# Two dense blocks fewer and two tails more in the first of three aggregations

**Profile.** One profiled execution on the slowest core, in us unless ns is written; L12 is line 12 of the kernel. 1 busy time (PEld: TensorE's weight loads), 2 busy tenths in 40 slices (PEclk: granted clock), 3 DMA queues, 4 the chain that ended last, 5 costly groups with the idle time before them and its releaser, 6 DMA issues.

```text
span 4435.7 us, 74727 instructions
## 1 busy us (share of the span) xinstructions
PE 3567.5 (80%) x26412; PEld 2898.1 (65%) x26412; DVE 2776.2 (63%) x7631; ACT 2163.5 (49%) x4235; POOL 2521.9 (57%) x2533
## 2 busy tenths in 40 slices
PE   0057777887888887788779999999998888888888
PEld 0045444554555554455459888999997888888887
DVE  4588656765656665566645766677664555655655
ACT  1323344444445444444436666677764444444444
POOL 7315645655554655555526666666664666666664
PEclk9999888998899999898889999999998999999999
DMA  6253233443443444444366676767777666666664
GB/s 174 58 125 93 85 108 100 126 120 118 117 122 112 129 118 118 120 120 122 107 224 216 219 231 215 233 220 236 235 228 250 204 203 193 209 205 210 210 205 153
DMA packets 521514, 731.27 MB, mean 165 GB/s; under 512 B 68718, under 2 KB 459603, under 8 KB 520635
## 3 DMA queue, kind: packets, MB, share of 16 engines
q1 hardware_dynamic: 347010, 406.66, 28.1%
q0 software_dynamic: 116048, 284.86, 22.4%
q10 hardware_dynamic: 58080, 34.88, 2.6%
HBM read 552.54 MB, written 174.54 MB: 164 GB/s over the span
## 4 chain that ended last, share of the span: by engine, by line
PE 69%; DVE 11%; issue 7%; another core or an unknown queue 7%; ACT 4%; DMA 1%; ACTq 0%; POOL 0%; DVEq 0%; SPq 0%; POOLq 0%
PE ps L1736 49%; PE ps L1700 10%; PE ps L1641 6%; DVE arena L2031 2%; DVE arena L2026 2%; ACT arena L1284 2%; PE ps L1676 2%; ACT cast_r L1400 2%; DVE cast_r L2213 1%; DVE cast_r L2211 1%; PE ps L1654 0%; PE ps L1666 0%; DVE arena L1871 0%; DMA table<-arena 0%
## 5 line engine op out<-in xcount | busy, mean ns | idle before, releaser
L1736 PE MATMUL ps<-Xr,cast_r 128*128 128x256 f32 (+1 forms) x12544 | 1755.3, 292 | 188.6 <-issue 65.8
L1501 POOL DMA_INDIRECT ring_r<-parts,arena x1322 | 1325.8, 1003 | 827.4 <-issue 337.1
L1736 PEld LDWEIGHTS ps<-Xr,cast_r 128*128 128x128 f32 x12544 | 1607.6, 194 | 253.0 <-issue 105.5
L1284 ACT ACTIVATE arena<-ps 128x392 fp8e3<-128x392 f32 x2048 | 973.2, 500 | 1192.4 <-PE ps L1700 814.8
L1501 POOL DMA_INDIRECT arena<-parts,arena x984 | 1025.4, 1042 | 789.4 <-PE ps L1641 500.2
L1700 PE MATMUL ps<-arena 128*128 128x196 bf16 (+1 forms) x5550 | 1085.3, 247 | 362.9 <-issue 194.3
L1400 ACT ACTIVATE cast_r<-arena 128x896 fp32r<-128x896 fp8e3 x1024 | 946.8, 950 | 823.4 <-PE ps L1736 690.5
L1736 PE MATMUL ps<-arena 128*128 128x388 bf16 x4900 | 1231.4, 347 | 35.2 <-DVEq L2106 21.4
L1700 PEld LDWEIGHTS ps<-arena 128*128 128x128 bf16 x5550 | 512.5, 104 | 662.5 <-issue 306.1
L2026 DVE TENSOR_TENSOR arena<-arena 128x384 bf16<-128x384 bf16 (+4 forms) x1618 | 563.9, 381 | 585.5 <-PE ps L1700 440.9
L2213 DVE TENSOR_TENSOR cast_r<-arena,ps 128x896 fp32r<-128x896 fp8e3 x384 | 414.7, 1085 | 409.2 <-PE ps L1736 326.4
(11 more groups left out here) (191 smaller groups left out, 1934.7 us busy)
## 6 DMA issues: line engine op xcount, KB each, us to landing
arena<-counts SPq DMA_DIRECT2D x97, 1568.0 KB
counts<-arena SPq DMA_DIRECT2D x50, 1568.0 KB
arena<-counts_late SPq DMA_DIRECT2D x27, 1568.0 KB
Xr<-parts SPq DMA_DIRECT2D x28, 896.0 KB, 12.3
counts_late<-arena SPq DMA_DIRECT2D x112, 196.0 KB
ring_r<-parts,arena POOLq DMA_INDIRECT x1322
arena<-table SPq DMA_DIRECT2D x294, 64.0 KB
arena<-parts,arena POOLq DMA_INDIRECT x984
```

Of the source, the lines that this page charges most:

```text
L1284: act.activation(to, ps[:, unit_bank(q), 0:(b - a) * tiles].rearrange("p (n a) -> p a n", n=b - a), ACT.Copy, saturate=False).then_inc(s_e ...
L1501: pool.indirect_dma_start(to, None, parts_of[nth], bass.IndirectOffsetOnAxis(ap=tail_idx[:, i, first + c:first + c + 1], axis=0)).then_inc ...
L1736: m = pe.matmul(bank(b, 0, w), counts_of, rows_of, start=e == 0, stop=e == tiles - 1, skip_group_check=True)
```

**Old kernel.**

- median of 3 runs: 4427.82 us (4418.64 to 4429.99)
- the profiled execution: 4437.45 us, span 4435.7 us
- busy share, TensorE / VectorE / ScalarE / GpSimd: 80% / 63% / 49% / 57%
- mean granted TensorE clock: 0.941
- dense products, all three aggregations (L1736): 4900 of 388 columns, 12544 of 256 columns
- visits (L1700): 5550
- tail matmuls (L1641): 984 in the first aggregation, 1322 in the others

**Reference program.**

```python
h = relu(layernorm(x))
# first aggregation (edges j -> i, normalised by degrees)
norm = deg_inv[src] * deg_inv[dst]
m = norm[:, None] * (h[dst] + h[dst] * h[src] @ W1.T + b1)
x = x + leaky_relu(segment_sum(m, dst))
h = relu(layernorm(x))
# second and third aggregation (mean over the neighbours)
h = relu(h @ Ws0.T + mean_neigh(h) @ Wn0.T + c0)
h = h @ Ws1.T + mean_neigh(h) @ Wn1.T + c1
return x + h
```

**Change tried.** The first aggregation takes 48 dense blocks and 50 tails; blocks 48 and 49 become tails there and are built late, in the second aggregation, which now has 16 late blocks and takes five bunches of four visits in each step. The second and third aggregations keep 64 dense steps and 34 tails. Three steps of the first aggregation (5, 21 and 37) take two tails each, the six smallest; the others take one, the smaller ones first, so that the largest stands in the last step. The step without a tail (PAUSE) goes. A step with two tails has three ticks instead of two, set at other places of the step. The buffer `u` has three places instead of two; some constant tiles move into the arena to make room.

```diff
-STEPS = (50, 64, 64)
+STEPS = (48, 64, 64)
-TAIL_EDGE = 283264
+TAIL_EDGE = 277504
-LATE_SPOTS = (10, 34, 58, 82)
+LATE_SPOTS = (8, 26, 44, 62, 80)
-PAUSE = 25
...
+        if nth == 0:
+            twos = tails - (GROUPS - 1)
+            two_at = [1 + int((k + 0.3) * (GROUPS - 1) / twos) for k in range(twos)]
+            ones, pairs = iter(range(tails - 2 * twos)[::-1]), iter(range(tails - 2 * twos, tails))
+            tails_first = [[]] + [[next(pairs), next(pairs)] if s in two_at else [next(ones)] for s in range(1, GROUPS)]
+        tail_order.append(firsts if nth else [i for here in tails_first for i in here])
...
+    store_at = [s + (e > LATE_SPOTS[-2]) for s, e in [spot_of(visits_to[q] - 1) for q in last_of_run]]
+    built_in = [{}, {store_at[(b + 1) * LATE_RUNS - 1] + 2: GROUPS + b for b in range(STEPS[1] - GROUPS)}, {}]
...
         def ticks_of(nth, s):
 
-            return range(2 * s, 2 * s + 2 if s < STEPS[nth] - 1 else places[nth])
+            first = places_to[nth][s - 2] + 2 if s >= 2 else 2 * s
+            return range(first, (places_to[nth][s - 1] if s else 0) + 2 if s < STEPS[nth] - 1 else places[nth])
...
-                w = starts_at[g] + 1 + 2 * e if e < 2 else in_slot(g, 0.44 + 0.36 * (e - 2) / max(1, len(due) - 3))
+                if e < 2:
+                    w = starts_at[g] + 1 + 2 * e
+                elif len(tail_at[0][s]) == 1:
+                    w = in_slot(g, 0.44 + 0.36 * (e - 2) / max(1, len(due) - 3))
+                else:
+                    w = in_slot(g, 0.18 + 0.14 * (e - 2) / max(1, n_first - 3) if k == 0 else 0.5 + 0.3 * (e - n_first) / (len(due) - n_first - 1))
...
+            js = ticks_of(0, s)
+            for e, j in enumerate(js):
+                take_before.setdefault(during(starts_at[g] + 1 if j == js[-1] else in_slot(s, 0.85 if j == js[-2] else 0.38)), []).append(j)
+                settle_before.setdefault(during(in_slot(g, ((0.22, 0.66) if len(js) == 2 else (0.16, 0.48, 0.76))[e])), []).append(j)
+                finish_before.setdefault(during(in_slot(g, ((0.4, 0.78) if len(js) == 2 else (0.28, 0.56, 0.84))[e])), []).append(j)
...
-                if nth == 0 and r >= 2:
-                    dve.wait_ge(s_ups, r - 1)
+                if nth == 0 and r >= 3:
+                    dve.wait_ge(s_ups, r - 2)
...
-                    dve.tensor_tensor(u[:, e, :], tin[:, i3 % DEEP, :], agg, ALU.mult).then_inc(s_u, 1)
+                    dve.tensor_tensor(u[:, r % 3, :], tin[:, i3 % DEEP, :], agg, ALU.mult).then_inc(s_u, 1)
```

More of the change, by code:

```diff
@@ L204, in program @@
         firsts = list(range(STEPS[nth] - GROUPS, tails))
-        tail_order.append(firsts if nth else [i for pair in zip(firsts[tails // 2 - 1::-1], firsts[tails // 2:]) for i in pair])
+        if nth == 0:
[4 more added lines that the diff above has]
+        tail_order.append(firsts if nth else [i for here in tails_first for i in here])
         sub_order.append([u for i in tail_order[nth] for u in subs_of[i]])
@@ L212, in program @@
     per_step = len(LATE_SPOTS) * LATE_AT_ONCE
-    steps_each = P // 2 // per_step
     assert all(visits_in[g] == P // 2 for g in range(GROUPS, STEPS[1])) and late_visits == (STEPS[1] - GROUPS) * P // 2
@@ L219, in spot_of @@
         return LATE_FROM + v // per_step, LATE_SPOTS[v % per_step // LATE_AT_ONCE]
-    late_from = LATE_FROM + steps_each + 2
-    built_in = [{}, dict(zip(range(late_from, late_from + steps_each * (STEPS[1] - GROUPS), steps_each), range(GROUPS, STEPS[1]))), {}]
-    assert max(built_in[1]) < STEPS[1] - 1
     run_of = [(unit_nodes[q][0] - HEAD) // LATE_RUN for q in range(len(units))]
@@ L226, in program @@
     late_stores = len(last_of_run)
+    store_at = [s + (e > LATE_SPOTS[-2]) for s, e in [spot_of(visits_to[q] - 1) for q in last_of_run]]
+    built_in = [{}, {store_at[(b + 1) * LATE_RUNS - 1] + 2: GROUPS + b for b in range(STEPS[1] - GROUPS)}, {}]
+    assert len(built_in[1]) == STEPS[1] - GROUPS and max(built_in[1]) < STEPS[1] - 1
     def stored_runs(b, n):
         return 16 * (GROUPS // 2 + (n + LATE_BUFS - 1 - b) // LATE_BUFS)
-    due_at, tail_at, dense_at, order, rank_at, places = [], [], [], [], [], []
+    due_at, tail_at, dense_at, order, rank_at, places, places_to = [], [], [], [], [], [], []
     for nth in range(3):
@@ L236, in program @@
         due_at.append([int(FIRST_DUE + (steps * tiles - 8 - FIRST_DUE) * before_sub[u] / before_sub[-1]) for u in range(n_subs)])
-        ends_at = {due_at[nth][subs_of[i][-1]] // tiles if nth else e + 1 + (e >= PAUSE - 1): i for e, i in enumerate(tail_order[nth])}
-        assert len(ends_at) == tails_of[nth] and min(ends_at) >= (2 if nth else 1) and max(ends_at) < steps
-        tail_at.append([ends_at.get(s) for s in range(steps)])
+        if nth == 0:
+            tail_at.append(tails_first)
+        else:
+            ends_at = {due_at[nth][subs_of[i][-1]] // tiles: i for e, i in enumerate(tail_order[nth])}
+            assert len(ends_at) == tails_of[nth] and min(ends_at) >= 2 and max(ends_at) < steps
+            tail_at.append([[ends_at[s]] if s in ends_at else [] for s in range(steps)])
         if nth == 0:
@@ L244, in program @@
             dense_at.append([built_in[nth][s] if s in built_in[nth] else next(kept) for s in range(steps)])
-        places.append(2 * steps + EMPTY)
-        pairs = [(dense_at[nth][s], None if tail_at[nth][s] is None else GROUPS + tail_at[nth][s]) for s in range(steps)]
-        tile_at = [t for pair in pairs for t in (pair if nth else pair[::-1])]
+        tails_here = [[GROUPS + i for i in here] or [None] for here in tail_at[nth]]
+        here_of = [[d] + a if nth else a + [d] for d, a in zip(dense_at[nth], tails_here)]
+        places_to.append([int(a) for a in np.cumsum([len(here) for here in here_of])])
+        places.append(places_to[nth][-1] + EMPTY)
+        assert len(here_of[-1]) == len(here_of[-2]) == 2
+        tile_at = [t for here in here_of for t in here]
         tile_at[-2:-2] = [None] * EMPTY
@@ L321, in program @@
         ident = sb("ident", [P, P])
-        ones_r = sb("ones_r", [P, P])
         iota_w = sb("iota_w", [P, P])
@@ L328, in program @@
         dinv = sb("dinv", [P, tiles])
-        s0 = sb("s0", [P, tiles])
-        s0b = sb("s0b", [P, tiles])
         flags_i = sb("flags_i", [1, 2], I32)
@@ L425, in program @@
         tri = part(P)
+        ones_r = part(P)
         rows_a, rows_b = (part(P) for _ in range(2))
@@ L449, in program @@
         WHOLE = iters // 16 * 16
-        place = [A_L + HOTS * LATE_HOT_COLS - (3 + 2 + DEEP) * P]
+        place = [A_L + HOTS * LATE_HOT_COLS - (3 + 2 + DEEP + 1) * P - 2 * tiles]
+        s0, s0b = (part(tiles) for _ in range(2))
         x1 = part(3, P)
@@ L455, in program @@
         xin = part(DEEP, P)
+        v = part(P)
         tin = part(DEEP, P)
         agg = part(P)
-        u = part(2, P)
-        v = part(P)
+        u = part(3, P)
         h = part(2, P)
@@ L574, in ticks_of @@
         def ticks_of(nth, s):
-            return range(2 * s, 2 * s + 2 if s < STEPS[nth] - 1 else places[nth])
+            first = places_to[nth][s - 2] + 2 if s >= 2 else 2 * s
+            return range(first, (places_to[nth][s - 1] if s else 0) + 2 if s < STEPS[nth] - 1 else places[nth])
+        last_first = ticks_of(0, GROUPS - 1)[0]
+        assert [j for s in range(GROUPS) for j in ticks_of(0, s)] == list(range(places[0]))
         def unit_bank(q):
@@ L582, in w1_bank @@
         def w1_bank(j):
-            return bank(7, 2 * P, 3 * P) if j < 2 * GROUPS - 2 else bank(5, 0, P)
+            return bank(7, 2 * P, 3 * P) if j < last_first else bank(5, 0, P)
         def stage_of(nth, s):
@@ L616, in program @@
             s = g - 1
-            due = [] if tail_at[0][s] is None else subs_of[tail_at[0][s]]
-            for e, n in enumerate(due):
-                w = starts_at[g] + 1 + 2 * e if e < 2 else in_slot(g, 0.44 + 0.36 * (e - 2) / max(1, len(due) - 3))
+            due = [(k, n) for k, i in enumerate(tail_at[0][s]) for n in subs_of[i]]
+            n_first = len([n for k, n in due if k == 0])
+            for e, (k, n) in enumerate(due):
+                if e < 2:
+                    w = starts_at[g] + 1 + 2 * e
+                elif len(tail_at[0][s]) == 1:
+                    w = in_slot(g, 0.44 + 0.36 * (e - 2) / max(1, len(due) - 3))
+                else:
+                    w = in_slot(g, 0.18 + 0.14 * (e - 2) / max(1, n_first - 3) if k == 0 else 0.5 + 0.3 * (e - n_first) / (len(due) - n_first - 1))
                 sub_after.setdefault(w, []).append(n)
@@ L622, in program @@
                 gather_at.setdefault(max(starts_at[1], w - 40), []).append(n)
[L623 to L628, removed]
+            js = ticks_of(0, s)
[3 more added lines that the diff above has]
+                finish_before.setdefault(during(in_slot(g, ((0.4, 0.78) if len(js) == 2 else (0.28, 0.56, 0.84))[e])), []).append(j)
+        last_due = subs_of[tail_at[0][-1][0]]
```

(57 more changed lines are left out.)

**After the run.** New time over old: 1.0264, so slower.

| | before | after |
|---|---|---|
| median, 10 runs each | 4423.53 us (4394.9 to 4444.17) | 4538.37 us (4520.41 to 4566.69) |
| the profiled execution, and its span | 4437.45 us, 4435.7 us | 4520.43 us, 4518.4 us |
| first aggregation, from 300 us to the second's first product | 1985.7 us | 2014.7 us |
| second aggregation | 1084.3 us | 1143.7 us |
| third aggregation, to the end | 1065.7 us | 1060.0 us |

The ratio is 1.0264, with an interval of 1.0234 to 1.0295. The change made the kernel 115 us slower by the medians; it was forecast 48 us faster.

A forecast was written before the change was run, and what follows sets the result against it. TensorE was taken to set the pace where the change acts, with other engines fitting beside it. 4427.8 - 78 + 13 + 4 + 12 = 4379, about 4380 us, range 4355 to 4410.

The forecast's parts named there:

- Two steps fewer give back 78 us, all of it on the path.: First aggregation: removing two steps of 39.0 us each, visits, one tail and ticks included, saves 78 us, all on the path.
- Two tails are 13 us in all.: First aggregation: two added tails cost 6 to 7 us each by matmuls and small products, 13 us in all.
- I add 4 us for waits in the three double steps.: First aggregation: about 36 gathers nearly fill GpSimd in each step with two tails, adding 4 us of waits over three steps.
- 128 visits more are 12 us.: Second aggregation: 128 visits moved there cost 17 us at most, partly hidden, so 12 us.
- The strongest way to a slower time: Fifth bunch delays casts, 1 us in 51 steps each; late gather-heavy steps lose over 20 us; about 4441 us, chance 0.07.
- The third aggregation stayed as it was: Third aggregation: claimed to stay unchanged, adding nothing to the sum.

**Why the prediction was wrong.**

**The main cause.** The kernel became 115 us slower (ratio 1.0264) and not 48 faster, because each gather of the tails cost more than before while two more tails brought more of them, and because five bunches in a step slowed the second aggregation. The prediction took TensorE as what sets the pace of the first aggregation and priced the change in TensorE's steps and matmuls. But TensorE was busy 80% of that stretch (1589 of 1986 us), and what makes up most of the rest is the gathers of the tails. Leaving them out took 465 us from the first aggregation of a kernel in the old sizes (1959.4 to 1494.6 us, the whole kernel at 0.8945 of before), while leaving out 770 of its 984 tail matmuls moved the time from 0.9975 to 0.996 of before. The change has fewer dense steps and more gathers. Of what it lost, about half lies in the first aggregation, where the gathers cost more than the schedule gave back, and half in the second, by the rate of the late bunches. With a kernel of the old sizes and the change's small edits as base, the profiles give:

| | base | changed | difference |
|---|---|---|---|
| first aggregation, almost no gathers | 1494.6 | 1459.0 | -35.6 |
| what all but a few of its gathers cost | 464.8 | 555.7 | +90.9 |
| second aggregation | 1083.4 | 1143.7 | +60.3 |
| third aggregation | 1069.2 | 1060.0 | -9.2 |
| sum | 4112.0 | 4218.4 | +106.4 |

These are single profiles, and kernels with an equal first aggregation differ by up to 41 us in it. The ratios of the whole kernels, from several runs each, agree: leaving out the gathers took 0.103 of before from the old sizes (0.9975 to 0.8945, some 456 us) and 0.132 from the changed kernel (1.0264 to 0.8942, some 585 us).

**"Two steps fewer give back 78 us, all of it on the path."** This step failed. 39.0 us was the time of a step with what its gathers cost in it. Without gathers the whole schedule of 48 blocks and 50 tails gave back 35.6 us, three double steps and two more tails included. The step was read right as a mean and was no price for what was removed: a dense block took away products and visits, and no gather. The kernel before had a hint of it in its own trace, in the one step that runs without a tail, against the one behind it (stretch, length, PE, PEld, DVE, ACT and POOL busy with their counts, granted clock, DMA share, GB/s):

```profile
1356.50:1382.70 26.20, 26.20 (x182) 18.14 (x183) 21.41 (x77) 16.80 (x41) 4.66 (x5) 0.93 0.32 97
1382.70:1422.80 40.10, 31.23 (x201) 19.50 (x199) 23.41 (x82) 18.70 (x47) 24.55 (x24) 0.91 0.42 126
```

TensorE was busy all of the 26.2 us with five gathers beside it, and idle for 9 of the 40.1 us with 23. This cheap step is among those that the change gave up.

**"Two tails are 13 us in all."** This step failed too, and it is the one that hid the cause. A tail was priced by its matmuls (0.22 us each) and small products. 0.485 us of the first aggregation went with each gather, so a tail of 25 costs 12 us by its gathers alone; two are 24 us. And the price rose: each gather left out of the changed kernel had cost 0.562 us (555.7 us over 988). Of the 90.9 us, 14 are the 29 gathers more that were left out there, at the old price; the other 77 are the higher price. With the shortest and longest profiles of equal first aggregations the prices are 0.47 to 0.51 us in the old sizes and 0.56 to 0.58 in the changed ones: the rise stands, its size is rough.

**Why each gather costs more stays open.** The order of the tails can do it: in 50 blocks, smallest first cost 85 us in the profile. But putting large and small in turn in the changed kernel gave nothing (2014.0 against 2014.7 us). Nor do the double steps explain more than a small part: with their second tails left out the three steps fell by 31.5 us together, of which 48 gathers at the old price are 23, and the kernel came from 1.0264 to 1.0186 of before.

**"I add 4 us for waits in the three double steps."** Too little, and for the reason of the tails: the second tails, of 16 gathers each, made these steps 10.5 us longer each, where 16 matmuls at 0.22 us and a third of the 4 us are 4.9. GpSimd had been held against its own capacity, 36 gathers in a step of 39 us, at 1.006 us each. By the timeline below even that was too little, as gathers start some 1.25 us apart, 0.30 us of "issue" between them, so 36 take 45 us. And it is not how they cost: GpSimd was busy 34 us of each of these steps of 48 to 55 us, and the cost is what the other engines lose.

**"128 visits more are 12 us."** Wrong in kind. With the old 14 late blocks, hence no visit more, five bunches in a step made the second aggregation 1144.9 us, as in the changed kernel (1143.7), where four bunches took 1083.4. By the ratios of the whole kernels the five bunches cost some 48 us. What was lost there comes with the denser rate, none measurably from the number of visits. The strongest way to a slower time had named this, at 1 us in each of 51 steps, by delayed casts; the size was nearly right, the cause not. TensorE's waits for ScalarE's casts did not rise. They are 14.2 us in the changed kernel and were 19.3 before:

```profile
PE ps L1736 <- ACT cast_r L1400: 19.3, 23, 4.2
```

Those of the visits for ScalarE's evictions did, from next to nothing to 43 us. Evicting one piece earlier took 30 us of them away and the aggregation came out only 8 us shorter (1143.7 to 1135.7), within the scatter, so what holds the denser schedule back was not found.

**How the gathers slow the first aggregation** is not shown, only that they do. A pause of the kernel before, in the timeline (start, us, instruction, idle before and its releaser; the order is that of time):

```profile
1311.03 0.49 PE L1736 MATMUL ps<-arena 128*128 128x388 bf16 x2
...
1313.02 1.03 POOL L1501 DMA_INDIRECT arena<-parts,arena  x1 [0.31 <-issue]
1314.35 0.95 POOL L1501 DMA_INDIRECT arena<-parts,arena  x1 [0.30 <-issue]
1315.61 0.95 POOL L1501 DMA_INDIRECT arena<-parts,arena  x1 [0.30 <-issue]
1317.22 0.50 ACT L1284 ACTIVATE arena<-ps 128x392 fp8e3<-128x392 f32 x1 [6.58 <-remote]
...
1317.77 0.35 PE L1700 MATMUL ps<-arena 128*128 128x196 bf16 x1 [6.25 <-ACT arena L1284]
...
1317.91 0.85 PE L1736 MATMUL ps<-arena 128*128 128x388 bf16 x2
```

From 1313.3 to 1317.2 us GpSimd's gathers are the only recorded work; the visit that ScalarE waits for had ended at 1311.2 by its record. The releaser named for TensorE is ScalarE, which stood idle itself. In the trace's record of semaphores the visits' counter is raised at 1312.23 us and next at 1317.19, just before ScalarE starts: TensorE's signal came 6 us after the modelled end of the visit. Whether the visit itself was late or only its signal, the trace does not tell, and some raises of this counter are missing from it. Such waits of ScalarE on "remote" came to 175 us between 500 and 1700 us with gathers and to none without. The windows before, in and after the pause, with the same columns as above (the granted clock is the third figure from the end):

```profile
1300.00:1311.50 11.50, 9.98 (x70) 6.30 (x67) 6.68 (x24) 4.36 (x9) 9.01 (x9) 1.00 0.42 114
1314.00:1317.70 3.70, 0.00 (x0) 0.00 (x0) 0.00 (x0) 0.48 (x2) 1.95 (x3) 0.50 0.31 78
1319.00:1321.00 2.00, 2.00 (x9) 0.95 (x8) 1.78 (x8) 2.00 (x8) 0.00 (x0) 0.50 0.00 0
```

Two products take 0.49 us before the pause and 0.85 after: the granted clock fell from 1.00 to 0.50, from 2.4 to 1.2 GHz, across the idle. So a pause costs twice, and the granted clock of the first aggregation, 0.91 with gathers and 0.98 without, goes with the pauses: without gathers TensorE was idle 309 us less and took 156 us less for the same instructions. The Trainium skill (TensorE: Matmul & The Clock Gate, "What's actually happening") says the same, that the clock follows how busy the engine has been lately, and these windows agree. Whether GpSimd's issues, the packets, the landing of the rows or other work of GpSimd that stands behind the gathers cause the pauses was not tried apart. Bandwidth alone is unlikely: the second aggregation ran its gathers at a DMA share of 0.70 and 227 GB/s, against 0.40 and 118 in the first, with TensorE busy 94% of the time.

**What was right.** The third aggregation stayed as it was (1060.0 against 1065.7 us), most single instructions kept their times, and the freed TensorE work was real: 31 us less busy in the first aggregation. It was not what the time hung on.

**What to carry to other kernels.**

Before work of one kind is traded for another, take each kind away once in a run of its own: here a kernel without gathers would have told that a tail costs its gathers (0.485 us each) and not its matmuls, which no group of instructions on the page said, and the one step without a tail in the trace of before pointed to it (26.2 us, against a mean of 39). A mean step time is the price of a step only if nothing else grows into the step; from 1000 to 1700 us a step took 37.2 us with gathers (1843 products) and 27.4 us without (2507), and the smaller number was the nearer price of a removed step. And how many bunches of extra work a steady step holds is a matter of rate: with the same visits the second aggregation took 60 us more at five bunches a step than at four.

**What the runs showed of the hardware.**

An indirect gather of 128 rows of 776 bytes, issued by GpSimd in 0.95 us, made the first aggregation 0.485 us longer on the mean, though in the kernel before no engine was recorded as waiting for its landing, and DMA stood at 0.40. The Trainium skill (SBUF — State Buffer, "Who interferes with whom") says that at the ports of SBUF only VectorE and GpSimd can hold each other up and that TensorE waits for nobody. No run here separates ports, so it isn't refuted, but without the gathers VectorE's busy time hardly fell (1280.72 to 1265.97 us) and TensorE's idle time fell from 391 to 82 us.

In the kernel with the old sizes the waits that the profile named before the visits, 177 us on "issue" and 123 us on ScalarE, went with the gathers, which those rows don't name.
